# Router spread over eight heads, scatters moved under the next projections, values and first scores moved among the query chunks, LN2 normalised by ScalarE

## The chip, the cores and the metric

One core of a Trainium2 chip runs the whole program. The metric is the device time of one execution in microseconds (us). The engines are PE (TensorE), DVE (VectorE), ACT (ScalarE) and POOL (GpSimd); SP issues most of the DMAs. Each engine runs its own instructions in the order written and waits on semaphores for the others.

## The reference

Eight batch elements of 512 tokens, width 256, go through one adaLN block:

```python
h = layernorm(x) * (1 + ca) + sa
x = x + ga * attention(h)            # RoPE, 16 query heads, 4 key/value heads of 128, causal
h = layernorm(x) * (1 + cb) + sb     # "LN2"
y = sum over the 2 chosen of 15 experts of swiglu(h) * softmax weight, + shared swiglu(h)
x = x + gb * y
```

The scales and shifts are rows of `silu(c) @ wmod`, one set for each batch element.

## The kernel before

Part one runs over the batch elements b = 0 to 7. Every product in it is made of three fp16 matmuls (hi by hi, hi by lo, lo by hi, `split_product`), so ACT writes a hi half of each operand and DVE the lo half. For each b there is a `project_phase` and an `attention`, written out for each engine.

**project_phase(b).** 20 chunks n of 128 columns: chunks 0 to 3 are the keys, 4 to 19 the queries of heads 0 to 15 (for b > 0 the first four are made at the end of the attention before). `project(b, n)` makes a chunk on PE (six matmuls of 512 columns); DVE multiplies it by the two rotation tables (`rot_products`, L887 and L890); SP swaps its halves by two DMAs (`swap_halves`); POOL adds up (`rope_sum`, L525); ACT casts (`rot_hi`, L655); DVE takes the rest (`rot_lo`, L895), four chunks later, as the buffers have four slots. Among the chunks stand, for b > 0, `project_out` of the element before (one head's output projection, twelve matmuls of 256 columns), and on DVE the first layernorm of the next element (L786, L800, L807). After the chunks stand the four value tiles (`project_v`, `values_hi`, `values_lo` L900), the scores of heads 0 to 2 (partly), `residual` of the element before (L933) and the last four `rot_lo`.

**attention(b).** At step h, PE makes scores of head h+3, transposes the probabilities of head h+1 (`transpose_p`, L1330) and makes probabilities by values of head h (`attend`). DVE takes row maxima (L908), lo halves of the transposed probabilities (L919) and of the head (L924), and 1/sum (L913); ACT casts (L676), exponentials (L669) and the head's hi half (L681); POOL multiplies the probabilities by 1/sum (`normalise`, L535). From step 13 on PE projects chunks 0 to 3 of the next element in place of scores.

**Element b-1 behind attention(b).** At steps 0 to 2 DVE takes the LN2 statistics of element b-1 and `normalise`s it (L814, four tiles); POOL finishes the row (`modulate`); at steps 4 and 5 it is transposed; at 6 come the logits, at 7 softmax and the top two (`router_choice`), at 8 the marks of the chosen experts (`router_marks`, ending with `hot16`, L1049), at 9 PE counts rows (`count`) and DVE works out destination rows (`expert_rows`, `router_rows`, ending with `idxs`, L1073). At steps 10 to 15 POOL scatters the element's rows to their experts by eight indirect DMAs (`scatter`, L541).

Parts two and three (experts over row tiles, then the sum) follow when all eight are done.

Of the kernel before, what the change touches and what calls it, by code (L numbers as in the profile page):

```python
# [7 lines left out]
def adaln_moe_kernel(nc, x, c_t, wmod, wqkv_t, wo_t, gate_t, w13_t, w2_t, rope, tabc, tokc, out):  # L8
# [61 lines left out]
    with ctx:  # L70
# [52 lines left out]
        vare = sb("vare", [128, TT], fp32, p1)  # L123
        cst = sb("cst", [128, 2, TT], fp32, p1)
# [89 lines left out]
        xn_set = sem("xn_set")  # L214

# [57 lines left out]
        LN2_AT, LN1_AT, SCATTER_AT = 4, 10, 10  # L273
# [33 lines left out]

        def chunk_bank(n):
            return n % 3 if n < 6 else 5 + n % 3
# [164 lines left out]
        def _(pool):  # L474
# [80 lines left out]
            def project_phase(b):  # L555

                for n in range(NKV - 1 if b > 0 else 0, NQK):
                    rope_sum(b, n)
                    if n == 4 and b + 1 < B:
                        inverse_std(ln1_s(b + 1))  # L560
                    if n == 16:
                        normalise(b, 0)
                if b > 0:
                    x_add(b - 1, 0)
                normalise(b, 1)
                if b > 0:
                    x_add(b - 1, 1)
                normalise(b, 2)

            def attention(b):  # L570

                for h in range(NH):
                    if h + AHEAD < NH:
                        normalise(b, h + AHEAD)
                    if b > 0:
                        if h == 0:
                            inverse_std(ln2_s(b - 1))
                        if h == 2 and b > 1:
# [3 lines left out]
                        if h == SCATTER_AT:  # L582
                            begin_scatter(b - 1)
                        for j in {10: (0,), 11: (1,), 12: (2,), 13: (3, 4), 14: (5, 6), 15: (7,)}.get(h, ()):
                            scatter(j)
# [7 lines left out]
            for b in range(B):  # L593
                project_phase(b)
                attention(b)
            end_scatter(B - 2)
# [36 lines left out]
        def _(act):  # L633
# [23 lines left out]
            def values_hi(b, m):  # L657
                act.wait_ge(v_product, b * TT + (m + 1))
                nc.scalar.activation(v_hi[:, m, :], ps[:, chunk_bank(NQK + m), :], ACT.Copy,
                                     scale=1.0 / WSCALE).then_inc(v_hi_set, 1)  # L660
# [22 lines left out]

            def router_exps(b):
                act.wait_ge(route_step, b * ROUTE + 2)
                for i in range(TT):
                    nc.scalar.activation(ex[:, i, 0:E], lg[:, i, 0:E], ACT.Exp, bias=lsum[:, 0, i:i + 1],
                                         accum_out=lsum[:, 1, i:i + 1]).then_inc(logits_exp, 1)

            def project_phase(b):  # L690

                for n in range(17):
                    rot_hi(b, n)
                    if n == 13:
                        exps(b, 0)
                exps(b, 1)
                values_hi(b, 0)
                rot_hi(b, 17)
                values_hi(b, 1)
                rot_hi(b, 18)  # L700
                values_hi(b, 2)
                exps(b, 2)
                rot_hi(b, 19)
                values_hi(b, 3)
                transposed_p(b, 0)

            def attention(b):

                for h in range(NH):
# [58 lines left out]
        def _(dve):  # L768
# [41 lines left out]
            def normalise(b, i):  # L810

                dve.wait_ge(mean_var, ln2_s(b) + 1)
                dve.wait_ge(rstd_set, ln2_s(b) + 1)
# [84 lines left out]
            def values_lo(b, m):  # L898
                dve.wait_ge(v_hi_set, b * TT + (m + 1))
                nc.vector.scalar_tensor_tensor(v_lo[:, m, :], ps[:, chunk_bank(NQK + m), :], 1.0 / WSCALE, v_hi[:, m, :],  # L900
# [36 lines left out]
            def project_phase(b):  # L937

                for n in range(NKV - 1 if b > 0 else 0, NQK):
                    if n >= RSLOTS:  # L940
                        rot_lo(b, n - RSLOTS)
                    rot_products(b, n)
# [9 lines left out]
                    if n == 16:  # L952
                        maxima(b, 0)
                    if n == 18:
                        inverse(b, 0)
                    if n == 19:
                        maxima(b, 1)
                if b > 0:
                    residual(b - 1)
                rot_lo(b, 16)  # L960
                values_lo(b, 0)
                inverse(b, 1)
                rot_lo(b, 17)
                values_lo(b, 1)
                rot_lo(b, 18)
                values_lo(b, 2)
                maxima(b, 2)
                rot_lo(b, 19)
                values_lo(b, 3)
                inverse(b, 2)  # L970
                transposed_p(b, 0)

            def attention(b):

                before, after = b > 0, b + 1 < B
                for h in range(NH):
# [15 lines left out]
                    if before:  # L992
# [3 lines left out]
                        if h in (1, 2):  # L996
                            normalise(b - 1, 2 * h - 2)
                            normalise(b - 1, 2 * h - 1)
                        if h == LN2_AT + 2:
                            router_logits(b - 1)  # L1000
                        if h == LN2_AT + 3:
                            router_choice(b - 1)
                        if h == LN2_AT + 4:
                            router_marks(b - 1)
                        if h == LN2_AT + 5:
                            expert_rows(b - 1)
                            router_rows(b - 1)
                    if after:
# [10 lines left out]
            def router_choice(b):  # L1019
# [10 lines left out]
                last.then_inc(route_step, 1)  # L1030
                dve.wait_ge(route_step, b * ROUTE + 5)
# [5 lines left out]
            def router_marks(b):  # L1037
                dve.wait_ge(route_step, b * ROUTE + 6)
                carrier()
                for k in range(2):  # L1040
                    for i in range(TT):
                        last = nc.vector.match_replace(out=rep[:, k, i, 0:22], in_to_replace=mx8[:, k, i, :],
                                                       in_values=prob[:, i, 0:22], imm_value=-2.0)
                last.then_inc(route_step, 1)
# [17 lines left out]
            def router_rows(b):  # L1062
# [3 lines left out]
                nc.vector.tensor_reduce(posf[:, :, :], posa[:, 0:2, :, :], AX.X, ALU.add).then_inc(dest_step, 1)  # L1066
                dve.wait_ge(dest_step, b * 5 + 5)
# [41 lines left out]
            router_marks(B - 1)  # L1109
            expert_rows(B - 1)  # L1110
            router_rows(B - 1)
            dve.wait_ge(running_counts, B + 1)
# [118 lines left out]
        def _(pe):  # L1231
# [24 lines left out]

            def project(b, n):
# [3 lines left out]
                if 3 <= n < 6 or n >= 9:  # L1261
                    pe.wait_ge(rope_products, b * NQK + n - 2)
                if n == 6 and b > 0:
                    pe.wait_ge(probs_t_lo, b * NH * PTB)
                if n in (7, 8) and b > 0:
                    pe.wait_ge(head_lo_set, b * NH + n - 8)
# [7 lines left out]
            def project_v(b, m):  # L1274

                if m < 3:
                    pe.wait_ge(rope_products, b * NQK + NQK - 2 + m)
                else:
                    pe.wait_ge(v_lo_set, b * TT + m - 2)
                t = slice(m * 128, (m + 1) * 128)  # L1280
                for k in range(KK):
                    last = split_product(ps[:, chunk_bank(NQK + m), :], hT_hi[:, k, t], hT_lo[:, k, t],
# [33 lines left out]
            def transpose_p(b, h):  # L1316
# [5 lines left out]
                for j in (0, 1, 3, 2):  # L1322
# [3 lines left out]
                    if h == 0 and j == 2:  # L1326
                        pe.wait_ge(v_lo_set, b * TT + 2)
# [7 lines left out]
            def attend(b, h):  # L1335
# [4 lines left out]
                else:  # L1340
                    pe.wait_ge(v_lo_set, b * TT + TT)
                vs = bass.ds(h // GRP * HD, HD)
# [8 lines left out]
            def project_phase(b):  # L1351

                for n in range(NKV if b > 0 else 0, NQK):
                    if b > 0:
                        project_out(b - 1, n - NKV)
                    project(b, n)
                    if n == 15:
                        scores(b, 0)
                    if n == 18:
                        scores(b, 1)  # L1360
                project_v(b, 0)
                project_v(b, 1)
                scores(b, 2)
                project_v(b, 2)
                transpose_p(b, 0)
                project_v(b, 3)

            def attention(b):

                before, after = b > 0, b + 1 < B  # L1370
                for h in range(NH):
# [7 lines left out]
                    if ln2 or ln1 or before and h in (LN2_AT + 2, LN2_AT + 5):  # L1379
# [7 lines left out]
                    if before and h == LN2_AT + 5:  # L1387
# [5 lines left out]
                    if before and h == LN2_AT + 6:  # L1393
# [155 lines left out]
```

## Time and profile before

| what | value |
|---|---|
| device time, median of 3 runs | 1542.56 us (1540.34 to 1543.39) |
| the profiled execution, its own time | 1543.03 us |
| its span in the trace | 1541.4 us |
| PE busy | 1318.2 us (86%) |
| DVE busy | 1318.8 us (86%) |
| ACT busy | 783.7 us (51%) |
| POOL busy | 857.4 us (56%) |
| shares of the chain that ended last | PE 37%, DVE 30%, ACT 11%, issue 11%, POOL 7% |

Busy is the union of an engine's instructions; a PE busy time is modelled, since matmuls overlap. The chain follows the last instruction back to whatever released each step. 1.6 us of the execution lie outside the span.

### The profile page before, as it was taken

The page shows a single profiled execution, that of the slowest core. Times are in us where ns is not written, and L with a number is a line of the kernel's source. Part 1 is how long each engine was busy: PE and PEld are TensorE (multiplying, and loading weights), DVE is VectorE, ACT ScalarE, POOL GpSimd, SP SyncE. Part 2 cuts the span into 40 slices and gives each one's busy share as a digit, 9 for nine tenths or more (in the row PEclk, how much of TensorE's full clock was granted, in tenths as well). Part 3 has the DMA queues.
Part 4 walks back from the last instruction along what each step waited for, and adds up shares of the span by engine and source line. Part 5 has one row for each costly group of instructions (what it writes and reads, how often), then busy time and mean ns, then how long its engine had stood idle before and what let it go on. Part 6 is the DMA issues. An engine that isn't in the chain of part 4 may idle for free.

```text
span 1541.4 us, 29609 instructions
## 1 busy us (share of the span) xinstructions
PE 1318.2 (86%) x9791; PEld 900.5 (58%) x9791; DVE 1318.8 (86%) x3096; ACT 783.7 (51%) x2179; POOL 857.4 (56%) x1058
## 2 busy tenths in 40 slices
PE   3479998999889898989998899889998529999960
PEld 0136665666566565656665666666565418888850
DVE  5698898889988988998899889987787468999968
ACT  3147626743773476257526743773486234444430
POOL 0365457566756665576557576756675040156555
PEclk7799999999999999999999999999999859999985
DMA  6530040123003210411140033004231163244437
GB/s 229 170 76 1 19 100 22 32 76 90 29 8 101 62 32 21 103 44 32 54 96 18 32 84 83 25 5 111 52 138 30 58 192 93 82 130 125 128 102 269
DMA packets 78640, 121.32 MB, mean 79 GB/s; under 512 B 11695, under 2 KB 49714, under 8 KB 77372
## 3 DMA queue, kind: packets, MB, share of 16 engines
q1 hardware_dynamic: 66588, 96.18, 22.9%
q0 software_dynamic: 7680, 19.06, 3.7%
q10 hardware_dynamic: 4224, 4.19, 0.8%
q8 instruction: 82, 1.34, 0.4%
q14 instruction: 66, 0.54, 0.1%
HBM read 49.96 MB, written 29.57 MB: 52 GB/s over the span
## 4 chain that ended last, share of the span: by engine, by line
PE 37%; DVE 30%; ACT 11%; issue 11%; POOL 7%; DMA 2%; POOLq 1%; SPq 1%; DVEq 0%
PE ps L1234 10%; PE ps L1236 9%; PE ps L1235 9%; ACT pr L669 6%; PE ps L1330 5%; DVE qk_lo L895 5%; POOL results L621 5%; DVE negm L908 4%; DVE turn L890 3%; ACT pt_hi L676 3%; DVE pt_lo L919 2%; DVE rt L887 2%; ACT qk_hi L681 1%; DVE v_lo L900 1%; POOL carry L362 1%
## 5 line engine op out<-in xcount | busy, mean ns | idle before, releaser
L535 POOL TENSOR_TENSOR pr<-pr,rinv 128x512 f32<-128x512 f32 (+3 forms) x512 | 360.7, 734 | 257.0 <-DVE rinv L913 257.0
L669 ACT ACTIVATE pr<-ps,negm 128x512 f32<-128x512 f32 (+3 forms) x512 | 268.9, 540 | 111.8 <-DVE negm L908 111.5
L525 POOL TENSOR_TENSOR rt<-rt 128x512 f32<-128x512 f32 x160 | 216.4, 1360 | 188.6 <-DMA rt<-turn 188.0
L676 ACT ACTIVATE pt_hi<-ps 128x512 f16<-128x512 f32 (+1 forms) x384 | 174.8, 528 | 117.6 <-PE ps L1330 116.7
L655 ACT CAST qk_hi<-rt 128x512 f16<-128x512 f32 x160 | 98.8, 622 | 251.3 <-POOL rt L525 251.3
L919 DVE SCALAR_TENSOR_TENSOR pt_lo<-ps,pt_hi 128x512 f16<-128x512 f32 (+1 forms) x384 | 215.1, 593 | 10.2 <-ACT pt_hi L676 4.9
L908 DVE TENSOR_REDUCE negm<-ps 128x1 f32<-128x512 f32 (+3 forms) x512 | 221.8, 478 | 0.0
L1234 PE MATMUL ps<-qk_hi 128*128 128x512 f16 (+3 forms) x512 | 155.2, 303 | 48.4 <-ACT pr L669 43.8
L1330 PE MATMUL ps<-ident,pr 128*128 128x128 f32 x1280 | 163.5, 274 | 18.3 <-DVE pt_lo L919 13.8
L895 DVE TENSOR_TENSOR qk_lo<-rt,qk_hi 128x512 f16<-128x512 f32 x160 | 144.7, 904 | 26.6 <-ACT qk_hi L655 26.6
L1330 PEld LDWEIGHTS ps<-ident,pr 128*128 128x128 f32 x1280 | 139.3, 141 | 27.6 <-issue 15.3
L1234 PE MATMUL ps<-pt_hi,v_hi 128*128 128x512 f16 (+3 forms) x512 | 153.9, 301 | 0.0
L1235 PE MATMUL ps<-pt_lo,v_hi 128*128 128x512 f16 (+3 forms) x512 | 153.9, 301 | 0.0
L1236 PE MATMUL ps<-qk_hi,qk_lo 128*128 128x512 f16 (+3 forms) x512 | 153.4, 300 | 0.0
L1235 PE MATMUL ps<-qk_lo,qk_hi 128*128 128x512 f16 (+3 forms) x512 | 153.3, 299 | 0.0
L1236 PE MATMUL ps<-pt_hi,v_lo 128*128 128x512 f16 (+3 forms) x512 | 147.3, 300 | 0.0
L1234 PE MATMUL ps<-hT_hi,wqkv_hi 128*128 128x512 f16 x320 | 123.5, 386 | 26.6 <-DVE turn L890 25.1
L924 DVE SCALAR_TENSOR_TENSOR qk_lo<-ps,qk_hi 128x512 f16<-128x512 f32 x128 | 88.0, 688 | 66.0 <-ACT qk_hi L681 66.0
L1235 PE MATMUL ps<-wo_lo,qk_hi 128*128 128x256 f16 x512 | 139.6, 273 | 0.0
L1236 PE MATMUL ps<-wo_hi,qk_lo 128*128 128x256 f16 x512 | 139.6, 273 | 0.0
L1234 PE MATMUL ps<-wo_hi,qk_hi 128*128 128x256 f16 x512 | 139.6, 273 | 0.0
L887 DVE TENSOR_TENSOR rt<-ps,ropes 128x512 f32<-128x512 f32 x160 | 110.4, 690 | 25.4 <-PE ps L1236 13.6
(196 smaller groups left out, 3166.9 us busy)
## 6 DMA issues: line engine op xcount, KB each, us to landing
rt<-turn SPq DMA_DIRECT2D x320, 128.0 KB, 2.3
xt<-expert_in SPq DMA_DIRECT2D x80, 130.0 KB, 2.1
yk<-results SPq DMA_DIRECT2D x16, 512.0 KB, 6.5
stage<-w_t SPq DMA_DIRECT2D x4, 1408.0 KB
expert_in<-hm_b SPq DMA_DIRECT2D x8, 512.0 KB, 5.3
xt<-expert_in SPq DMA_DIRECT2D x32, 128.0 KB, 2.1
out<-yo ACTq DMA_DIRECT2D x8, 512.0 KB, 5.3
xs<-x SPq DMA_DIRECT2D x1, 3584.0 KB, 13.0
```

Of the source, the lines that this page charges most:

```text
L525: nc.gpsimd.tensor_tensor(rt1[:, r, :], rt1[:, r, :], rt2[:, r, :], ALU.subtract).then_inc(qk_rotated, 1)
L535: last = nc.gpsimd.tensor_tensor(p, p, rinv[:, slot, i:i + 1].to_broadcast([128, w]), ALU.mult)
L669: nc.scalar.activation(pr[:, slot, P_AT[i]:P_AT[i] + w], ps[:, bank, col:col + w], ACT.Exp, bias=negm[:, slot, i:i + 1], accum_out=rsum[:, ...
L676: nc.scalar.activation(pt_hi[:, h % 2, at:at + w], ps[:, bank, 0:w], ACT.Copy, scale=PSCALE).then_inc(probs_t_hi, 1)
L887: nc.vector.tensor_tensor(rt1[:, r, :], ps[:, chunk_bank(n), :], ropes[:, 0, :], ALU.mult)
L895: nc.vector.tensor_tensor(qk_lo[:, n, :], rt1[:, n % RSLOTS, :], qk_hi[:, n, :], ALU.subtract).then_inc(qk_lo_set, 1)
L908: nc.vector.tensor_reduce(negm[:, slot, i:i + 1], ps[:, bank, col:col + 128 * (i + 1)], AX.X, ALU.max, negate=True).then_inc(max_ready, 1)
L919: nc.vector.scalar_tensor_tensor(pt_lo[:, h % 2, at:at + w], ps[:, bank, 0:w], PSCALE, pt_hi[:, h % 2, at:at + w], ALU.mult, ALU.subtract) ...
L1234: nc.tensor.matmul(dst, a_hi, b_hi, start=first, stop=False, skip_group_check=True)
L1235: nc.tensor.matmul(dst, a_hi, b_lo, start=False, stop=False, skip_group_check=True)
L1236: return nc.tensor.matmul(dst, a_lo, b_hi, start=False, stop=last, skip_group_check=True)
L1330: last = nc.tensor.transpose(ps[:, bank, col + (i - j) * 128:col + (i - j + 1) * 128], pr[:, h % GRP, at:at + 128], ident[:, :])
```

## The change

**Router.** Logits stay at step 6. Choice goes to step 8, the copies after it (`router_weights`) to 9, the two halves of the marks to 10 and 11, the comparison that gives `hot16` (`router_hot`) to 12, PE's count and `expert_rows` to 13, `router_rows` to 14, the last part with `idxs` (`router_idxs`) to 15. **Scatters** of an element go from steps 10 to 15 into the next project_phase, one after each `rope_sum` of n = 3 to 10; those of element 6 follow attention(7). **Values and scores.** `project_v` 0 to 3 follow chunks 6, 8, 10 and 12, scores of heads 0 to 2 chunks 11, 14 and 17, with their exponentials, maxima and sums; `residual` comes before chunk 18; from chunk 6 on the three banks 5 to 7 are handed out over chunks and value tiles together. The `rot_lo` of chunks 16 to 19 go to attention steps 1, 2, 3 and 7, the `rot_hi` of 18 and 19 to steps 0 and 1. POOL's `normalise` of heads 0 and 1 and `x_add` move up among the chunks; PE projects out one head earlier. **LN2.** DVE's four `normalise` instructions become four of ACT at the ends of steps 1 and 2, computing x·rstd + shift; POOL makes the shift with two small instructions more.

```diff
-        LN2_AT, LN1_AT, SCATTER_AT = 4, 10, 10
+        LN2_AT, LN1_AT, COUNT_AT = 4, 10, 13
+        V_AT = {6: 0, 8: 1, 10: 2, 12: 3}
+        S_AT = {11: 0, 14: 1, 17: 2}
+        ROT_AT = {1: 16, 2: 17, 3: 18, 7: 19}
...
+            def mean_shift(b):
+                nc.gpsimd.tensor_scalar(nmean[:, :], mv[:, :, 0], -1.0, 1.0, ALU.mult, ALU.mult).then_inc(mean_negated, 1)
+                pool.wait_ge(mean_negated, b + 1)
+                pool.wait_ge(rstd_set, ln2_s(b) + 1)
+                nc.gpsimd.tensor_tensor(shift[:, :], nmean[:, :], rstd[:, :], ALU.mult).then_inc(shift_set, 1)
...
             def project_phase(b):
+                if b > 1:
+                    begin_scatter(b - 2)
                 for n in range(NKV - 1 if b > 0 else 0, NQK):
                     rope_sum(b, n)
+                    if b > 1 and 0 <= n - 3 < 2 * TT:
+                        scatter(n - 3)
...
-                    if n == 16:
+                    if n == 12:
                         normalise(b, 0)
-                if b > 0:
-                    x_add(b - 1, 0)
-                normalise(b, 1)
-                if b > 0:
-                    x_add(b - 1, 1)
+                    if n == 15:
+                        normalise(b, 1)
+                    if b > 0 and n in (17, 18):
+                        x_add(b - 1, n - 17)
                 normalise(b, 2)
...
+            def normalise(b, i):
+                act.wait_ge(rstd_set, ln2_s(b) + 1)
+                act.wait_ge(shift_set, b + 1)
+                nc.scalar.activation(xn[:, i, :], xs[:, b * TT + i, :], ACT.Identity, bias=shift[:, i:i + 1],
+                                     scale=rstd[:, i:i + 1]).then_inc(xn_set, 1)
...
-                for n in range(17):
+                for n in range(NQK - 2):
                     rot_hi(b, n)
-                    if n == 13:
-                        exps(b, 0)
...
+                    if n + 2 in V_AT:
+                        values_hi(b, V_AT[n + 2])
+                    if n + 2 in S_AT:
+                        exps(b, S_AT[n + 2])
                 transposed_p(b, 0)
...
+                    if b > 0 and h in (1, 2):
+                        normalise(b - 1, 2 * h - 2)
+                        normalise(b - 1, 2 * h - 1)
+                    if h < 2:
+                        rot_hi(b, NQK - 2 + h)
...
-                nc.vector.tensor_scalar(xn[:, i, :], xs[:, b * TT + i, :], mv[:, i, 0:1], rstd[:, i:i + 1],
-                                        ALU.subtract, ALU.mult).then_inc(xn_set, 1)
...
+                    if n == 18 and b > 0:
+                        residual(b - 1)
                     rot_products(b, n)
...
+                    if n - 1 in V_AT:
+                        values_lo(b, V_AT[n - 1])
+                    if n in S_AT:
+                        maxima(b, S_AT[n])
+                    if n - 1 in S_AT:
+                        inverse(b, S_AT[n - 1])
                 transposed_p(b, 0)
...
+            def unit_free(b, q):
+                if q >= 3:
+                    n, m = UNITS[q - 3]
+                    if m is None:
+                        pe.wait_ge(rope_products, b * NQK + n + 1)
+                    else:
+                        pe.wait_ge(v_lo_set, b * TT + m + 1)
...
                 for n in range(NKV if b > 0 else 0, NQK):
                     if b > 0:
-                        project_out(b - 1, n - NKV)
+                        for h in (0, 1) if n == NKV else (n - NKV + 1,):
+                            if h < NH:
+                                project_out(b - 1, h)
                     project(b, n)
...
+                    if n in V_AT:
+                        project_v(b, V_AT[n])
+                    if n in S_AT:
+                        scores(b, S_AT[n])
                 transpose_p(b, 0)
-                project_v(b, 3)
```

## Rows read from the trace of the kernel before

**Rows 1.** Windows: batch 3 by stage; length, busy PE, PEld, DVE, ACT, POOL.

```profile
476.00:541.30 65.30, 60.62 (x418) 38.89 (x417) 61.59 (x107) 24.90 (x62) 41.23 (x37) 1.00 0.33 80
541.30:609.40 68.10, 62.57 (x512) 43.13 (x510) 61.54 (x169) 51.07 (x157) 42.26 (x62) 1.00 0.07 22
609.40:619.80 10.40, 10.40 (x72) 6.53 (x71) 7.68 (x15) 4.37 (x9) 6.39 (x8) 1.00 0.27 78
```

**Rows 2.** Windows: chunks 4 to 19 and what follows, batches 3 and 0.

```profile
479.10:521.50 42.40, 42.40 (x297) 28.10 (x295) 40.81 (x68) 11.21 (x23) 22.98 (x19) 1.00 0.41 97
521.50:541.30 19.80, 15.12 (x101) 8.59 (x100) 17.79 (x34) 13.08 (x38) 15.48 (x17) 1.00 0.12 28
...
58.00:100.10 42.10, 22.77 (x100) 9.69 (x101) 40.48 (x69) 11.22 (x24) 21.70 (x18) 0.84 0.38 88
100.10:118.60 18.50, 15.16 (x101) 8.72 (x100) 16.19 (x32) 13.08 (x38) 13.01 (x15) 1.00 0.19 44
```

**Rows 3.** Timeline of PE among the chunks: start, length, instruction.

```profile
480.48 0.27 PE L1234 MATMUL ps<-wo_hi,qk_hi 128*128 128x256 f16 x1
...
481.79 0.38 PE L1234 MATMUL ps<-hT_hi,wqkv_hi 128*128 128x512 f16 x1
...
483.09 0.27 PE L1234 MATMUL ps<-wo_hi,qk_hi 128*128 128x256 f16 x1
```

**Rows 4.** Timeline of PE in a plain head of batch 0.

```profile
133.75 1.26 PE L1330 MATMUL ps<-ident,pr 128*128 128x128 f32 x10
134.85 0.38 PE L1234 MATMUL ps<-pt_hi,v_hi 128*128 128x512 f16 x1
...
138.73 1.26 PE L1330 MATMUL ps<-ident,pr 128*128 128x128 f32 x10
```

**Rows 5.** Timeline of ACT in that head; in brackets the idle time before.

```profile
134.40 1.36 ACT L676 ACTIVATE pt_hi<-ps 128x512 f16<-128x512 f32 x3 [1.09 <-PE ps L1330]
...
137.67 0.52 ACT L669 ACTIVATE pr<-ps,negm 128x256 f32<-128x256 f32 x1
```

**Rows 6.** Timeline of DVE after chunk 19 of batch 3.

```profile
522.71 1.68 DVE L908 TENSOR_REDUCE negm<-ps 128x1 f32<-128x512 f32 x4
524.31 1.22 DVE L933 SCALAR_TENSOR_TENSOR xn<-ps,rows_b 128x1024 f32<-128x1024 f32 x1
...
526.95 0.68 DVE L900 SCALAR_TENSOR_TENSOR v_lo<-ps,v_hi 128x512 f16<-128x512 f32 x1
```

**Rows 7.** Timeline of DVE in attention of batch 2.

```profile
401.87 0.68 DVE L924 SCALAR_TENSOR_TENSOR qk_lo<-ps,qk_hi 128x512 f16<-128x512 f32 x1
...
402.55 1.44 DVE L814 TENSOR_SCALAR xn<-xs,mv,rstd 128x256 f32<-128x256 f32 x2
...
407.02 0.68 DVE L924 SCALAR_TENSOR_TENSOR qk_lo<-ps,qk_hi 128x512 f16<-128x512 f32 x1
...
433.20 0.69 DVE L924 SCALAR_TENSOR_TENSOR qk_lo<-ps,qk_hi 128x512 f16<-128x512 f32 x1 [0.88 <-ACT qk_hi L681]
...
434.79 0.18 DVE L1022 RECIPROCAL lsum<-lsum 128x4 f32<-128x4 f32 x1 [0.82 <-ACT ex L687]
...
439.90 0.68 DVE L924 SCALAR_TENSOR_TENSOR qk_lo<-ps,qk_hi 128x512 f16<-128x512 f32 x1
...
442.14 0.83 DVE L1049 TENSOR_SCALAR hot<-rep 128x60 f16<-128x60 f32 x1
...
446.62 0.68 DVE L924 SCALAR_TENSOR_TENSOR qk_lo<-ps,qk_hi 128x512 f16<-128x512 f32 x1
...
454.01 0.68 DVE L924 SCALAR_TENSOR_TENSOR qk_lo<-ps,qk_hi 128x512 f16<-128x512 f32 x1
```

**Rows 8.** Timeline of POOL in the first of these heads.

```profile
402.72 2.88 POOL L535 TENSOR_TENSOR pr<-pr,rinv 128x512 f32<-128x512 f32 x4 [1.60 <-DVE rinv L913]
```

**Rows 9.** Single lines over the span: shortest, median and longest in ns.

```profile
L895 DVE TENSOR_TENSOR qk_lo<-rt,qk_hi x160: 659/684/2472, 56.8 to 1109.7; 128x512 f16<-128x512 f32 x160
...
L541 POOL DMA_INDIRECT expert_in<-hm_b,idxs x64: 956/985/2437, 315.0 to 1252.6; - x64
```

More of the change, by code:

```diff
@@ L123, in adaln_moe_kernel @@
         vare = sb("vare", [128, TT], fp32, p1)
+        nmean = sb("nmean", [128, TT], fp32, p1)
+        shift = sb("shift", [128, TT], fp32, p1)
         cst = sb("cst", [128, 2, TT], fp32, p1)
@@ L306, in ln2_n, with value_bank @@
             return min(2 * b + 2, 2 * B - 1)
+        V_AT = {6: 0, 8: 1, 10: 2, 12: 3}
+        S_AT = {11: 0, 14: 1, 17: 2}
+        ROT_AT = {1: 16, 2: 17, 3: 18, 7: 19}
+        UNITS = []
+        for n in range(6, NQK):
+            UNITS.append((n, None))
+            if n in V_AT:
+                UNITS.append((None, V_AT[n]))
+        Q_POS = {n: q for q, (n, m) in enumerate(UNITS) if m is None}
+        V_POS = {m: q for q, (n, m) in enumerate(UNITS) if m is not None}
         def chunk_bank(n):
-            return n % 3 if n < 6 else 5 + n % 3
+            return n % 3 if n < 6 else 5 + Q_POS[n] % 3
+        def value_bank(m):
+            return 5 + V_POS[m] % 3
         def ln1_s(b):
@@ L581, in attention @@
                             modulate(b - 1, h - 2)
[L582 to L585, printed above, removed]
                     if b + 1 < B:
@@ L595, in _ @@
                 attention(b)
+            begin_scatter(B - 2)
+            for j in range(2 * TT):
+                scatter(j)
             end_scatter(B - 2)
@@ L995, in attention @@
                             statistics(ln2_s(b - 1), (b - 1) * TT)
-                        if h in (1, 2):
-                            normalise(b - 1, 2 * h - 2)
-                            normalise(b - 1, 2 * h - 1)
                         if h == LN2_AT + 2:
                             router_logits(b - 1)
-                        if h == LN2_AT + 3:
+                        if h == COUNT_AT - 5:
                             router_choice(b - 1)
-                        if h == LN2_AT + 4:
-                            router_marks(b - 1)
-                        if h == LN2_AT + 5:
+                        if h == COUNT_AT - 4:
+                            router_weights(b - 1)
+                        if h == COUNT_AT - 3:
+                            router_marks(b - 1, 0)
+                        if h == COUNT_AT - 2:
+                            router_marks(b - 1, 1)
+                        if h == COUNT_AT - 1:
+                            router_hot(b - 1)
+                        if h == COUNT_AT:
                             expert_rows(b - 1)
+                        if h == COUNT_AT + 1:
                             router_rows(b - 1)
+                        if h == COUNT_AT + 2:
+                            router_idxs(b - 1)
+                    if h in ROT_AT:
+                        rot_lo(b, ROT_AT[h])
                     if after:
@@ L1035, in router_choice, with router_marks, router_hot @@
                 nc.vector.tensor_copy(wtp[:, :, :], rep[:, 0, :, 0:2].rearrange("p t k -> p k t")).then_inc(route_step, 1)
[L1037 to L1044, printed above, removed]
+            def router_marks(b, k):
+                if k == 0:
+                    dve.wait_ge(route_step, b * ROUTE + 6)
+                    carrier()
+                for i in range(TT):
+                    last = nc.vector.match_replace(out=rep[:, k, i, 0:22], in_to_replace=mx8[:, k, i, :],
+                                                   in_values=prob[:, i, 0:22], imm_value=-2.0)
+                if k == 1:
+                    last.then_inc(route_step, 1)
+            def router_hot(b):
                 dve.wait_ge(route_step, b * ROUTE + 7)
@@ L1255, in rows_transpose @@
                 last.then_inc(rows_transposed, 1)
+            def unit_free(b, q):
[5 more added lines that the diff above has]
+                        pe.wait_ge(v_lo_set, b * TT + m + 1)
+                elif q == 0 and b > 0:
+                    pe.wait_ge(probs_t_lo, b * NH * PTB)
+                elif b > 0:
+                    pe.wait_ge(head_lo_set, b * NH + q - 2)
             def project(b, n):
@@ L1378, in attention @@
                         transpose_p(b, h + 1)
-                    if ln2 or ln1 or before and h in (LN2_AT + 2, LN2_AT + 5):
+                    if ln2 or ln1 or before and h in (LN2_AT + 2, COUNT_AT):
                         pe.wait_ge(head_lo_set, b * NH + h)
@@ L1386, in attention @@
                         logits(b - 1)
-                    if before and h == LN2_AT + 5:
+                    if before and h == COUNT_AT:
                         count(b - 1)
@@ L1392, in attention @@
                         pe.wait_ge(route_step, (b - 1) * ROUTE + 1)
-                    if before and h == LN2_AT + 6:
+                    if before and h == COUNT_AT + 1:
                         pe.wait_ge(running_counts, b + 1)
```

72 lines of the change are left out of this document (19 added, 53 removed).

## The prediction, written before the changed kernel was run

> **What bounds the kernel now.** I first cut one batch into stages [rows 1] (batches 1 to 7 repeat within about a microsecond). In each stage see how little idle time is left to PE and DVE, and that they lose it in different places. From step 0 to step 12 of attention 68.1 us pass, PE has work in 62.6, DVE in 61.5. Over the last three steps PE never rests (10.4 of 10.4). From there to the first head of the next batch 65.3 us pass, with PE at 60.6 and DVE at 61.6.
>
> The last stage, cut again [rows 2], shows where its idle time lies: while chunks 4 to 19 run PE is busy 42.40 of 42.40 us and DVE 40.81; in the 19.8 us behind them PE falls to 15.1, and DVE (17.8) sets the pace. Batch 0 has no output projections, so there DVE bounds the chunks (40.5 of 42.1).
>
> The timeline of single heads gives the rest. A plain head repeats in 138.73 - 133.75 = 4.98 us [rows 4]; ACT waits 1.09 us of it for PE's transposes [rows 5], which wait for ACT's last exponential to free a bank. A head with two normalise instructions takes 407.02 - 401.87 = 5.15 us; 1.44 of it is normalise, so DVE's own work is 3.71 [rows 7]. A head therefore takes about max(4.98, 3.71 + extra), and 1.27 us of extra DVE work are free in it. The three router heads take 6.70, 6.72 and 7.39 us (starts of L924) [rows 7]: each has some 3 us of extra work and overruns the free space.
>
> **The change part by part.**
>
> *Router, steps 0 to 12.* The first router head has 6.70 - 3.71 = 3.0 us of extra; 0.82 of it is a wait for ACT [rows 7], which goes, as the exponentials are a head old at step 8; choice and copies share the other 2.2, 1.1 each. The second has 3.0 too: hot16 with its neighbours some 1.6 (0.83 of it L1049) [rows 7], so the marks 1.4, 0.7 a half. The four pieces at steps 8 to 11 fit into 1.27. The two router heads without a transposition fall to 4.98; the third stands beside a row transposition (eight small transposes on PE, where ten take 1.10 us [rows 4], so 0.9 for both heads, 0.45 each): 5.43. Saving 20.81 - 15.39 = 5.4 us a batch. Bounds: 0 if DVE work only moves, 5.4 if all fits.
>
> *LN2 normalise.* Two heads of 5.15 fall to 4.98: 0.3 us. ACT gets four instructions instead. Its nearest row is the 128x256 exponential, 0.52 us [rows 5]; two take 0.9 to 1.04 and lie behind the last exponential, in the 1.09 us for which ACT waits anyway. Step 1 has a rot_hi there too (0.5): 0.4 us beyond the cover. If the two new POOL instructions finish late, ACT's queue stands, with pt_hi and the next exponentials behind it, and PE waits for those; by my estimate they end a few tenths before ACT comes: I add 0.4 us for that (bounds 0 and 1.5).
>
> *rot_lo at steps 1, 2, 3, 7.* 0.68 us alone, up to 2.47 [rows 9]. It starts right behind 1/sum, where normalise started (402.55), and POOL's multiplication begins only at 402.72 [rows 8]; so I take 0.68, inside 1.27, for nothing. If that cover went, every us is paid in full.
>
> Steps 0 to 12 together: -5.4 - 0.3 + 0.4 + 0.4 = -4.9, 63.2 us.
>
> *Steps 13 to 15.* PE was full and gets the count. Hot16 ends about 1.4 us after head 12's lo half. By estimate PE ends attend(12) some 1.9 us before that lo half is done (exponentials, cast and L924, 0.6 us each, stand between), then has 1.30 of project and 1.10 of transposes to do [rows 3, 4], so it arrives some 0.5 us after the lo half and waits 0.9; the count of fourteen small matmuls is another 0.9. Together +1.8 (bounds 0, and 2.4 = 7.39 - 4.98, all that the third router head now loses [rows 7]). Rows and idxs fall into steps without maxima, where DVE has 7.68 of 10.4 [rows 1]; some delay of chunk 2 may be left, in the next sum.
>
> *Chunk stage.* PE's own sum: an output projection 1.31, a chunk 1.30, so a value tile 1.30 [rows 3]; attend and scores 3.88 together, scores a bit over half, 2.1 [rows 4]. Chunk 3 1.3, 16 x 1.31, 16 x 1.30, 4 x 1.30, three scores 6.3, then two transposes, scores and attend 6.1: 60.7 us without a wait (60.0 if scores of 1.85 wait for nothing). DVE's 61.6 loses four rot_lo (0.66 to 2.47 each [rows 9], taken as 1 us) and gets idxs (1 us): 58.6. Value lo halves (0.68 each), one set of maxima (1.68) and residual (1.22) only move from the stretch behind into the chunks [rows 6]. Two engines that near to full meet with some friction: 1.0 us. So 65.3 to 61.7, -3.6 (bounds 0, if DVE keeps the pace, and -5.3).
>
> The scatters add 8 x 0.985 us to POOL [rows 9]. POOL is busy 23.0 of 42.4 there [rows 2], about 11.5 in the half that gets them; 19.4 of some 26 us is still room, and a sum is needed by DVE only four chunks later, so nothing. POOL waits ahead of them for idxs, which DVE has written before it starts chunk 2, so no sum waits behind. After attention(7) the last eight lie beside sixteen output projections, 21 us of PE.
>
> *Batch 0.* The 18.5 us behind the chunks become 6.1 + 1.3 (cast and lo half), DVE's chunks get 2.7 + 1.7, and the four rot_lo fit in plain heads: -6.7; with friction -6.
>
> *Sum.* 7 x (-4.9 + 1.8 - 3.6) - 6 = -53. The profiled execution took 1543.03 us, 1.6 over its span, so 1490. It lies 0.5 above the median of the runs, which I leave out.
>
> **A rule against it.** The longest rot_lo took 2472 ns, the shortest 659, for the same shape [rows 9]: beside POOL's work this instruction is slowed. The Trainium skill (SBUF — State Buffer, Who interferes with whom) says that a DVE instruction with two SBUF inputs and a GpSimd instruction that reads SBUF exclude each other, and that issue order decides which of them blocks. By that rule the order at the end of a head is all that matters, and the trace has it in the change's favour: normalise starts at 402.55 [rows 7], POOL's four strips behind it at 402.72, and they then take 2.88 us [rows 8]. That the order turns where rot_lo stands is the first rival.
>
> **The rivals.**
>
> 1. *POOL goes first* (0.15). Each rot_lo in attention waits for POOL's first strip, 512 of 1280 columns of 2.88, 1.15 us. Then extra is 1.83, the head 5.54, +0.56 over four heads and eight batches: +18, 1508. For it: the 2472. Against it: the order of starts [rows 7, 8].
> 2. *The chunk stage doesn't shrink* (0.13). DVE is at 40.8 of 42.4 there and gets about 6 us more in it, while POOL's two normalise and x_add move up among the rot_lo: if DVE then sets the pace, the 3.6 and the 6 are gone: 1490 + 25 + 6 = 1521. Against it: in batch 3 PE has no gap in it now.
> 3. *All fits* (0.07): heads -5.7, steps 13 to 15 +0.9, chunks -5.3, batch 0 -7: -78, 1465.
> 4. *Slower: the scatters choke the rotation* (0.07). POOL works them between the sums. Six batches have 26 - 11.5 = 14.5 us of room for eight; the 53 us are eaten at 8.8 beyond it, so from (14.5 + 8.8) / 8 = 2.9 us a scatter on. At 3.5: 6 x 13.5 = 81 us, 1571. For it: one took 2.437; against it: the median is 985 [rows 9].
> 5. *Nothing moves* (0.03): another wait takes the place of each, 1543.
>
> **The numbers.** The forecast has 0.55, its own range 1478 to 1502. 1466 to 1518 holds it, the first rival, and the second and third where they come only in part: about 8 in 10. Faster by over 0.2% (3 us, about what a measurement can tell from no change): 0.55 + 0.15 + 0.13 + 0.07 = 0.90; within it 0.03; slower 0.07.
>
> **What would show it.** Right: steps 7 to 9 at 5.0 to 5.4 us each; the stretch behind chunk 19 at 7 to 9 us, the chunk stage at 61 to 63; L814 gone from DVE and no wait of ACT for shift over 0.5 us; PE waiting about 1 us for L1049 at step 13. Wrong: heads 1, 2, 3, 7 over 5.4 with rot_lo over 1.3 us (rival 1); a wait of PE on L890 or L900 in each chunk (rival 2); POOL's sums late behind L541, and DVE waiting for ACT's rot_hi (rival 4). The prediction fails most easily if DVE becomes the bound of the chunks, since I count nothing for how unevenly work falls on single chunks.

## The result and the profile after

The changed kernel takes 1506.03 us (median of four runs, 1503.74 to 1507.68) where the kernel before took 1541.45 on the same chip: a ratio of 0.977 [0.976, 0.979]. That is 35 us less, not 53. The profiled execution has a span of 1506.0 us.

I cut it at the ends of the heads' lo halves on DVE (L949 now), as the stages of [rows 1, 2] are cut. Windows of batch 3, columns as in [rows 1]: length, busy PE, PEld, DVE, ACT, POOL, then the granted clock, DMA share, GB/s. First the three stages, then the chunk stage from chunk 4 on in three pieces (chunks 4 to 11, 11 to 19, what follows), then a stretch of 4.2 us that is explained below.

```profile
464.80:529.20 64.40, 61.97 (x422) 40.24 (x420) 57.34 (x108) 24.12 (x61) 44.26 (x41) 0.97 0.39 95
529.20:594.40 65.20, 62.26 (x497) 42.78 (x496) 57.15 (x157) 52.82 (x163) 43.93 (x65) 1.00 0.07 19
594.40:605.30 10.90, 10.90 (x85) 6.89 (x84) 9.62 (x24) 4.44 (x9) 3.48 (x5) 1.00 0.11 26
...
468.70:495.00 26.30, 24.01 (x146) 14.61 (x145) 23.06 (x41) 6.43 (x11) 20.14 (x19) 0.94 0.46 117
495.00:522.40 27.40, 27.40 (x197) 18.42 (x196) 24.11 (x44) 11.79 (x34) 17.73 (x18) 1.00 0.30 73
522.30:529.20 6.90, 6.76 (x53) 4.31 (x52) 6.58 (x14) 5.39 (x16) 5.22 (x5) 1.00 0.33 77
...
489.80:494.00 4.20, 4.20 (x19) 2.46 (x18) 2.75 (x5) 1.11 (x2) 2.25 (x2) 0.59 0.47 124
```

Against [rows 1, 2]: the stretch behind chunk 19 went from 19.8 to 6.9 us, as it was meant to. But the chunks grew: the whole stage, 65.8 us before by this cut ([rows 1] begins half a microsecond later), takes 64.4, where 61.7 was forecast. Attention to step 12 fell from 68.1 to 65.2, where 63.2 was forecast. Steps 12 to 15 rose by 0.5 in batches 1 to 6 and fell by 1.5 in batch 7. Over the whole program, up to the last head (the rest kept its 347 us):

| part | forecast, us | measured, us |
|---|---|---|
| steps 0 to 12, batches 1 to 7 | -34 | -21.7 |
| steps 12 to 15 | +13 | +1.3 |
| chunk stage, batches 1 to 7 | -25 | -12.5 |
| batch 0 | -6 | -2.8 |
| sum | -53 | -35.6 |

Two things stand out. The chunk stage isn't the same in all batches: 61.0 us in batch 1, which has no scatters yet, 60.3 in batch 7, which has no layernorm work for a next batch, and 62.8 to 65.5 between. And step 0 to 1, 5.6 us before, is now 6.5 to 8.1.

The waits of PE name both. First before, then after: releaser, us in total, times, longest.

```profile
PE ps L1234 <- ACT pr L669: 43.8, 44, 3.1
PE ps L1416 <- DVE hot L1049: 22.6, 8, 14.5
...
PE ps L1330 <- DVE v_lo L900: 2.5, 4, 0.7
PE ps L1330 <- POOL pr L535: 2.0, 1, 2.0
```

```profile
PE ps L1455 <- DVE hot L1076: 15.7, 2, 14.5
PE ps L1267 <- DVE v_lo L925: 15.0, 9, 2.6
PE ps L1371 <- POOL pr L559: 11.8, 8, 2.0
...
PE ps L1267 <- ACT pr L696: 5.5, 14, 2.2
```

The waits for exponentials went from 43.8 to 5.5 us and those for hot16 by 7. In their place stand two new ones: for the value tiles' lo halves (15.0) and for POOL's normalise (11.8).

**The first new wait.** PE's timeline between chunk 10 and the value tile behind it in batch 3, then DVE's; in brackets the idle time before an instruction and its releaser.

```profile
486.50 0.38 PE L1269 MATMUL ps<-hT_hi,wqkv_lo 128*128 128x512 f16 x1
489.17 0.39 PE L1267 MATMUL ps<-wqkv_hi,hT_hi 128*128 128x512 f16 x1 [2.29 <-DVE v_lo L925]
...
489.83 0.60 PE L1267 MATMUL ps<-wqkv_hi,hT_hi 128*128 128x512 f16 x1
```

```profile
485.83 0.69 DVE L912 TENSOR_TENSOR rt<-ps,ropes 128x512 f32<-128x512 f32 x1
486.44 0.68 DVE L915 TENSOR_TENSOR turn<-ps,ropes 128x512 f32<-128x512 f32 x1
487.04 1.08 DVE L839 SCALAR_TENSOR_TENSOR hm_a<-xn,rstd,rows_a 128x256 f32<-128x256 f32 x1
488.04 0.47 DVE L832 SCALAR_TENSOR_TENSOR xn<-xs,mv,rows_a 128x256 f32<-128x256 f32 x1
488.43 0.68 DVE L925 SCALAR_TENSOR_TENSOR v_lo<-ps,v_hi 128x512 f16<-128x512 f32 x1
...
494.95 0.69 DVE L912 TENSOR_TENSOR rt<-ps,ropes 128x512 f32<-128x512 f32 x1 [2.39 <-PE ps L1269]
```

Value tiles now share a ring of three banks with the chunks. A tile's bank is free for PE only after its lo half. PE's instruction at 489.17 is value tile 2, whose bank holds tile 1; the lo half of that stands on DVE behind the products of chunk 9 (L912, L915) and the layernorm work of the next batch (L839, L832), though ACT had finished its cast at 482.85 (below). PE stands 2.29 us for it. Soon after, its matmuls take 0.60 us instead of 0.38: the granted clock is 0.59 from 489.8 to 494.0, most of it at 1.2 GHz, where it was full before PE stood. That costs another 4.2 x 0.41 = 1.7 us, and DVE in turn waits 2.39 for PE. In batches 2 to 6 the longest wait of this kind is 2.0 to 2.5 us, and the clock fell behind four of these five; in batch 1 it is 0.5.

**The second.** POOL's timeline at the start of attention of batch 3 (head 0 ends at 529.2), and ACT's (its first line is the cast spoken of above).

```profile
526.29 1.26 POOL L530 TENSOR_TENSOR xs<-xs,xn 128x512 f32<-128x512 f32 x1
527.52 1.27 POOL L549 TENSOR_TENSOR rt<-rt 128x512 f32<-128x512 f32 x1
528.74 5.46 POOL L559 TENSOR_TENSOR pr<-pr,rinv 128x512 f32<-128x512 f32 x8
...
535.76 0.20 POOL L524 TENSOR_TENSOR shift<-nmean,rstd 128x4 f32<-128x4 f32 x1
536.55 3.11 POOL L559 TENSOR_TENSOR pr<-pr,rinv 128x512 f32<-128x512 f32 x4 [0.59 <-DVE rinv L938]
```

```profile
482.26 0.59 ACT L686 ACTIVATE v_hi<-ps 128x512 f16<-128x512 f32 x1
...
532.24 1.36 ACT L703 ACTIVATE pt_hi<-ps 128x512 f16<-128x512 f32 x3 [2.75 <-PE ps L1371]
...
536.05 1.09 ACT L715 ACTIVATE xn<-xs,shift,rstd 128x256 f32<-128x256 f32 x2
```

The eight strips from 528.74 are normalise of heads 2 and 3. Head 2's stands last in POOL's order, behind both x_add and the sum of chunk 19. That was so before too, but then 19.8 us behind chunk 19 covered it, and now 6.9 do: its transposes are late, and ACT waits 2.75 us for them. The two ACTIVATE for LN2 take 1.09 us and wait for nothing: shift was written at 535.96.

**What went as forecast** is seen in DVE's timeline of the same attention: the lo half of a rotation in a head, and the ends of three heads with router work.

```profile
536.39 0.66 DVE L920 TENSOR_TENSOR qk_lo<-rt,qk_hi 128x512 f16<-128x512 f32 x1
...
567.45 0.69 DVE L949 SCALAR_TENSOR_TENSOR qk_lo<-ps,qk_hi 128x512 f16<-128x512 f32 x1 [0.88 <-ACT qk_hi L708]
...
572.43 0.69 DVE L949 SCALAR_TENSOR_TENSOR qk_lo<-ps,qk_hi 128x512 f16<-128x512 f32 x1 [0.50 <-ACT qk_hi L708]
...
577.92 0.68 DVE L949 SCALAR_TENSOR_TENSOR qk_lo<-ps,qk_hi 128x512 f16<-128x512 f32 x1
...
583.32 0.69 DVE L949 SCALAR_TENSOR_TENSOR qk_lo<-ps,qk_hi 128x512 f16<-128x512 f32 x1 [0.71 <-ACT qk_hi L708]
```

rot_lo begins 0.16 us ahead of POOL's strips at 536.55 and takes 0.66 us. The router heads of [rows 7], 6.70, 6.72 and 7.39 us, are 4.98, 5.49 and 5.40.

The second of them holds the choice and stays half a microsecond above the forecast's 4.98. POOL's strips there, then DVE's product that makes the router's probabilities (the same instruction before, over the span: min, median and max ns):

```profile
573.28 2.75 POOL L559 TENSOR_TENSOR pr<-pr,rinv 128x512 f32<-128x512 f32 x4 [1.87 <-DVE rinv L938]
573.30 1.10 DVE L1046 TENSOR_TENSOR prob<-ex,lsum 128x60 f32<-128x60 f32 x1
...
L1024 DVE TENSOR_TENSOR prob<-ex,lsum x8: 220/220/222, 292.0 to 1236.8; 128x60 f32<-128x60 f32 x8
```

This product took 0.22 us where it stood before. Now it is recorded 0.02 us behind POOL's first strip, which takes 1.04, and it takes 1.10 us, in all seven attentions with a router.

### The profile page after: what moved, and what is told of

It reads as the page before. It is cut to its first block, busy times and chain, and to the rows that moved or that the text cites. A ratio compares the mean times of both kernels' runs of the same rounds, so it can differ in the third digit from the quotient of the medians.

```text
span 1506.0 us, 29631 instructions
## 1 busy us (share of the span) xinstructions
PE 1321.7 (88%) x9791; PEld 905.4 (60%) x9791; DVE 1279.1 (85%) x3068; ACT 791.5 (53%) x2207; POOL 863.7 (57%) x1072
## 4 chain that ended last, share of the span: by engine, by line
PE 44%; DVE 16%; POOL 14%; issue 13%; ACT 7%; DMA 4%; SPq 1%; POOLq 1%; DVEq 0%
PE ps L1267 13%; PE ps L1269 12%; PE ps L1268 12%; PE ps L1371 5%; POOL results L648 5%; POOL pr L559 4%; ACT pr L696 3%; DVE qk_lo L920 2%; DVE turn L915 2%; DMA rt<-turn 2%; ACT pt_hi L703 2%; POOL rt L549 2%; DVE rt L912 1%; PE ps L1286 1%; DVE negm L933 1%
## 5 line engine op out<-in xcount | busy, mean ns | idle before, releaser
L559 POOL TENSOR_TENSOR pr<-pr,rinv 128x512 f32<-128x512 f32 (+3 forms) x512 | 365.4, 745 | 179.1 <-DVE rinv L938 179.1
L549 POOL TENSOR_TENSOR rt<-rt 128x512 f32<-128x512 f32 x160 | 209.6, 1313 | 230.4 <-DMA rt<-turn 229.7
L1371 PE MATMUL ps<-ident,pr 128*128 128x128 f32 x1280 | 164.0, 275 | 18.0 <-POOL pr L559 11.8
L920 DVE TENSOR_TENSOR qk_lo<-rt,qk_hi 128x512 f16<-128x512 f32 x160 | 143.2, 895 | 12.5 <-ACT qk_hi L682 12.5
L949 DVE SCALAR_TENSOR_TENSOR qk_lo<-ps,qk_hi 128x512 f16<-128x512 f32 x128 | 88.5, 691 | 75.5 <-ACT qk_hi L708 75.5
L912 DVE TENSOR_TENSOR rt<-ps,ropes 128x512 f32<-128x512 f32 x160 | 110.3, 689 | 47.5 <-PE ps L1269 39.6
```

The source lines that it names most:

```text
L549: nc.gpsimd.tensor_tensor(rt1[:, r, :], rt1[:, r, :], rt2[:, r, :], ALU.subtract).then_inc(qk_rotated, 1)
L559: last = nc.gpsimd.tensor_tensor(p, p, rinv[:, slot, i:i + 1].to_broadcast([128, w]), ALU.mult)
L912: nc.vector.tensor_tensor(rt1[:, r, :], ps[:, chunk_bank(n), :], ropes[:, 0, :], ALU.mult)
L920: nc.vector.tensor_tensor(qk_lo[:, n, :], rt1[:, n % RSLOTS, :], qk_hi[:, n, :], ALU.subtract).then_inc(qk_lo_set, 1)
L1371: last = nc.tensor.transpose(ps[:, bank, col + (i - j) * 128:col + (i - j + 1) * 128], pr[:, h % GRP, at:at + 128], ident[:, :])
```

## The experiments

My theory after this: the forecast's gains are there, and two orders of work give part back, the value lo half on DVE and normalise of head 2 on POOL. The rivals: the scatters among the sums are the loss, or DVE is simply too full in the chunks. Ratios are to the kernel before, run on the same chip.

**e1_router**: the router's spread and the scatters' new place, alone.

```diff
-                        if h == LN2_AT + 4:
-                            router_marks(b - 1)
+                        if h == COUNT_AT - 4:
+                            router_weights(b - 1)
+                        if h == COUNT_AT - 3:
+                            router_marks(b - 1, 0)
...
+                    if b > 1 and 0 <= n - 3 < 2 * TT:
+                        scatter(n - 3)
```

> Router spread and scatters moved, on the kernel before; LN2, values, scores and the last rotations as before. Theory (the parts act in different places and add up): heads 8 to 10 fall from 20.8 us together to about 16, as in the changed kernel, the steps 13 to 15 rise by 0.5, and the scatters among the chunks cost 0 to 2 us in batches 2 to 7: 7 x -4.4 + 6 x 1 = -25 us, so about 1517. Rival (the gain belongs to the combination, since DVE work only moves): under 10 us of gain, over 1531.

1519.13 us, 0.987 [0.985, 0.989]: as the theory has it. Steps 0 to 12 take 63.2 us in each batch from 1 to 6, 4.9 less, where the router's own term was 5.4, and steps 12 to 15 10.9. The chunk stage rises to between 66.9 and 67.8 in batches 2 to 6, 0.8 to 2.5 more, so the scatters aren't free there; in batch 7, which has scatters but no layernorm work for a next batch, it stays at 64.2.

**e2_ln2**: LN2 normalised by ACT, alone.

```diff
+                    if b > 0 and h in (1, 2):
+                        normalise(b - 1, 2 * h - 2)
+                        normalise(b - 1, 2 * h - 1)
...
-                nc.vector.tensor_scalar(xn[:, i, :], xs[:, b * TT + i, :], mv[:, i, 0:1], rstd[:, i:i + 1],
-                                        ALU.subtract, ALU.mult).then_inc(xn_set, 1)
```

> LN2 normalised by ScalarE, on the kernel before, nothing else changed. Theory: two heads of 5.15 us fall to ACT's and PE's 5.0, at the most 0.3 us a batch: -2 us, 1540 (1538 to 1543). Rival (ACT sits in the loop of a head, so its two instructions at steps 1 and 2 lengthen it): +0.5 us at each of two steps, +7 us, 1548.

1539.17 us, 0.999 [0.998, 1.000]. It is worth no more than the 0.4 us a batch by which steps 0 to 12 shrink.

**e3_values**: values, first scores, residual and the last rotations moved, alone.

```diff
+        V_AT = {6: 0, 8: 1, 10: 2, 12: 3}
+        S_AT = {11: 0, 14: 1, 17: 2}
+        ROT_AT = {1: 16, 2: 17, 3: 18, 7: 19}
...
+                    if h in ROT_AT:
+                        rot_lo(b, ROT_AT[h])
```

> Values, first scores, residual, POOL's normalise and x_add and the last four rotations moved, on the kernel before; router, scatters and LN2 normalise as before. Theory: the stretch from the last head to the first head of the next batch falls from 65.1 to about 61 us, as in batch 1 of the changed kernel, which has no scatters there; head 1 loses 1.3 us as POOL's normalise of head 2 comes late, and the rotations at steps 1, 2 and 7 meet full heads and cost 0.6 each: 7 x (-4.1 + 1.3 + 1.8) - 3 = -10 us, 1531. Rival (the chunks are bound by DVE whatever stands there): no gain or a loss, 1541 or more.

1540.85 us, 1.000 [0.999, 1.001]: I was wrong here. The chunk stage is 60.3 to 62.6, about as expected, but steps 0 to 12 rise to between 70.2 and 73.4. Part is step 0 to 1 (6.6 to 8.6 us). The rest is rot_lo in heads that are still full: 6.0 us each at steps 1 to 2 and 2 to 3, beside DVE's own normalise, and 7.3 beside the router's choice. Before, these heads took 5.15 and 6.69, so a rot_lo costs 0.8 and 0.6 there. So its cover in the heads is room that the other two parts make. The three parts alone give 21 + 1 less and nothing; together 35.

**e4_late**: the eight scatters at chunks 11 to 18 instead of 3 to 10.

```diff
-                    if b > 1 and 0 <= n - 3 < 2 * TT:
-                        scatter(n - 3)
+                    if b > 1 and 0 <= n - 11 < 2 * TT:
+                        scatter(n - 11)
```

> The changed kernel with the eight scatters after the sums of chunks 11 to 18 in place of 3 to 10. Theory (the scatters slow DVE just where it also has the next layernorm and the value halves, and PE waits there for a bank that DVE frees late): chunks 4 to 11 fall from 26.3 us to about 23.3 in batches 2 to 6, as in batch 1, and chunks 11 to 19 stay at PE's 27.4: 5 x -2.8 = -14 us, 1492. Rival (a scatter costs the same wherever it stands): chunks 4 to 11 fall and chunks 11 to 19 grow by as much, 1506.

1530.62 us, 0.994 [0.992, 0.996]: both theories wrong. In batches 2 to 6 chunks 4 to 11 do fall, from between 24.3 and 26.5 us to between 22.8 and 23.5. But chunks 11 to 19, some 27.4 in the changed kernel, rise to 31.9 to 33.6. Windows of batch 3: chunks 4 to 11, then 11 to 19.

```profile
470.30:493.80 23.50, 22.31 (x146) 13.92 (x144) 21.14 (x40) 6.73 (x11) 12.22 (x11) 1.00 0.39 89
493.80:527.40 33.60, 28.19 (x195) 18.97 (x194) 31.82 (x44) 11.72 (x34) 23.88 (x23) 0.95 0.31 81
```

DVE is busy 31.8 us there, but with stretched instructions. Its timeline, POOL's beside it, and PE's wait:

```profile
519.33 4.96 DVE L920 TENSOR_TENSOR qk_lo<-rt,qk_hi 128x512 f16<-128x512 f32 x1
524.22 1.21 DVE L958 SCALAR_TENSOR_TENSOR xn<-ps,rows_b 128x1024 f32<-128x1024 f32 x1
```

```profile
518.76 0.98 POOL L565 DMA_INDIRECT expert_in<-hm_b,idxs  x1 [0.17 <-issue]
519.78 2.75 POOL L559 TENSOR_TENSOR pr<-pr,rinv 128x512 f32<-128x512 f32 x4
522.49 1.25 POOL L549 TENSOR_TENSOR rt<-rt 128x512 f32<-128x512 f32 x1
```

```profile
PE ps L1371 <- DVE xn L958: 5.4, 1, 5.4
```

One rot_lo takes 4.96 us: it begins while a scatter runs and ends 0.55 us after the five POOL instructions that follow it without a gap. Residual (L958) stands behind it on DVE, and PE waits 5.4 us for that.

**e5_vlo**: the value lo half ahead of the rotation products and the layernorm work.

```diff
+                    if n - 1 in V_AT:
+                        values_lo(b, V_AT[n - 1])
                     if n == 18 and b > 0:
                         residual(b - 1)
                     rot_products(b, n)
...
-                    if n - 1 in V_AT:
-                        values_lo(b, V_AT[n - 1])
```

> The changed kernel with each value tile's lo half ahead of the next chunk's rotation products and of the layernorm work, in place of behind them. Theory (in batches 2 to 6 PE waits 2.3 us for a bank that DVE frees late, and DVE then waits 2.4 us for PE): the wait goes and chunks 4 to 11 fall from 26.3 us to 24: 5 x -2.3 = -12 us, 1494. Rival (DVE's own 23.0 us and the slowed rotations set that stretch): -3 us at the most, 1503 or more.

1486.57 us, 0.964 [0.962, 0.966], 19.5 less than the change: the theory held, by more than it asked for. The chunk stage takes 60.3 to 62.1 us, scatters and all. Here the waits of PE:

```profile
PE ps L1371 <- POOL pr L559: 13.0, 8, 2.8
...
PE ps L1267 <- DVE v_lo L925: 0.6, 1, 0.6
```

In batch 3 the stage falls from 64.4 to 60.3; of these 4.1 us the wait was 2.3 and the clock 1.7. The expectation had only the waits: over the seven stages, 18.4 us less in the profiled executions, 6.8 are clock. Batch 0 gains too: its head 0 ends at 112.3 instead of 115.4. Steps 0 to 1 give some 3 us back: PE's waits for POOL there rise from 11.8 to 13.0 us, and the clock fell behind three of them in place of one.

**e6_pool**: POOL's normalise of head 2 right behind sum 18, both x_add ahead of that.

```diff
-                    if b > 0 and n in (17, 18):
-                        x_add(b - 1, n - 17)
-                normalise(b, 2)
+                    if b > 0 and n == 17:
+                        x_add(b - 1, 0)
+                        x_add(b - 1, 1)
+                    if n == 18:
+                        normalise(b, 2)
```

> The changed kernel with POOL's two x_add together after the sum of chunk 17 and its normalise of head 2 after the sum of chunk 18, ahead of that of chunk 19. Theory (step 0 to 1 takes 6.5 to 8.1 us in place of 5.6, because PE's transposes of head 2 wait for that normalise): the first interval falls to 5.6, 7 x -1.4 = -10 us, 1496. Rival (the transposes are late for another reason, or the sum of chunk 19 is then late and costs as much at step 3): under 3 us, 1503 or more.

1494.18 us, 0.969 [0.968, 0.971], 11.9 less than the change. Step 0 to 1 is 5.6 us in every batch again, and steps 0 to 12 are 9.8 us less over seven batches (63.6 to 63.8 each, 62.6 in batch 7). Of PE's two new waits only this one went:

```profile
PE ps L1269 <- DVE v_lo L927: 15.1, 9, 3.4
...
PE ps L1373 <- POOL pr L559: 0.4, 1, 0.4
```

The chunk stages are 4.0 us less too. That isn't shown to be the edit's: 3.4 of it are clock, which fell in two of the seven stages here and in four in the changed kernel's profile, behind waits of about the same lengths.

**e7_all**: both.

> The two edits before together. If they act in different places, the sum of both: -22 us, 1484. If both only shift the same wait, no better than the better one, 1494.

1476.92 us, 0.958 [0.956, 0.959]: 29 less than the change, where the two add to 31, so they are separate losses. It is the fastest of all. Its chunk stage of batch 3 and its waits:

```profile
453.30:513.50 60.20, 60.06 (x421) 39.59 (x420) 55.57 (x107) 24.24 (x61) 45.70 (x44) 1.00 0.41 101
```

```profile
PE ps L1269 <- DVE v_lo L927: 0.9, 1, 0.9
PE ps L1373 <- POOL pr L559: 0.4, 1, 0.4
```

PE now has work in 60.06 of 60.20 us of the chunk stage: it is the bound there.

**e8_rot**: the lo halves of chunks 16 and 17 back behind chunk 19.

```diff
-        ROT_AT = {1: 16, 2: 17, 3: 18, 7: 19}
+        ROT_AT = {3: 18, 7: 19}
...
+                rot_lo(b, 16)
+                rot_lo(b, 17)
                 transposed_p(b, 0)
```

> The changed kernel with the lo halves of chunks 16 and 17 back behind chunk 19, in place of attention steps 1 and 2. Theory (in the heads they were free, since they start before POOL's multiplication and fit beside DVE's 3.7 us; behind the chunks DVE sets the pace): 0.7 to 1.6 us each in eight batches, 1517 to 1525; steps 1 and 2 stay at 5.3 and 5.0. Rival (they cost the heads as much as the chunks, being DVE work either way): 1506.

1503.56 us, 0.976 [0.973, 0.978], no different from the change: the theory's loss didn't come. The stretch behind chunk 19 grows by 1.2 us (6.9 to 8.1), but in that time POOL gets on with normalise of head 2, and step 0 to 1 falls to between 5.6 and 5.9. Steps 1 to 3 keep 5.3 and 5.0 us with or without rot_lo, so for DVE it was free there. For POOL it wasn't. POOL's strips at step 1 of batch 3 here, and a wait of PE in the changed kernel that is gone here:

```profile
535.63 2.75 POOL L559 TENSOR_TENSOR pr<-pr,rinv 128x512 f32<-128x512 f32 x4 [0.59 <-DVE rinv L938]
```

```profile
PE ps L1286 <- POOL hm_b L543: 2.1, 7, 0.3
```

Behind a rot_lo the strips take 3.11 us at both steps in all batches, without it 2.75. The rows that POOL then finishes (hm_b) come later, PE waits for them at step 3, and step 3 to 4 takes 5.83 us in the changed kernel and 5.48 here. Time gained ahead of a late POOL is lost again at the first reader of its result.

## Why the forecast was right in sign and too large

The bound views were right: ACT's exponentials and the router heads were what PE and DVE waited for, and both went. The sign held, and 1506 lies within 1466 to 1518, though above the forecast's own 1478 to 1502. The mechanism was right in most parts; the size was wrong in several terms. The two that the experiments bear out, POOL's order and the value tiles' bank, are waits for which the forecast counted little or nothing.

- *Router, -5.4 a batch.* Nearly: -4.9 in e1_router. That its 63.2 us equal the forecast's sum is chance, since that sum has LN2 and the covers in it too. The missing 0.5 is the head of the choice, 5.49 for 4.98. I gave choice 1.1 us of DVE; it takes 1.7 there (573.12 to 574.81), because its product now meets POOL's strip and grows from 0.22 to 1.10 us. This is read from the timelines; no run isolates it.
- *LN2, -0.3, and 0.4 for a late shift.* The first is right (e2_ln2), and so is the 0.4 for rot_hi at step 1: step 1 to 2 is 4.91 in e2_ln2 and 5.3 with it. The late shift was given to the wrong instruction. ACT doesn't wait for it in the changed kernel. What POOL has late is normalise of head 2. It was hidden by the stretch behind chunk 19, and the change takes 13 us of that away; I counted the gain and not what lost its cover. The step that failed is "I add 0.4 us for that": POOL's lateness measured 1.4 us a batch (9.8 / 7 in e6_pool).
- *rot_lo in the heads for nothing.* Right for DVE as long as it begins ahead of POOL's strips (0.66 us at 536.39) and the head has room; e3_values shows the price without that room, 0.6 to 0.8 a head. I left out what POOL pays, 0.36 us for each, and that costs 0.35 a batch at step 3 (e8_rot). Rival 1, POOL first, is out for rot_lo, though its 1508 is close to the 1506 measured: heads 1, 2 and 7 take 5.3, 5.0 and 5.0 us with 0.66 each, head 3 5.83 with 1.04. Its mechanism struck the router's product.
- *Steps 13 to 15, +1.8.* Too much: +0.5 in batches 1 to 6. There PE doesn't wait for hot16 at all (10.90 busy of 10.90), so the estimate of when PE arrives was off by the whole 0.9, and the small matmuls cost less than the other 0.9. Only in batch 7, which has no chunks of a next batch to project, it waits 1.1.
- *Chunk stage, -3.6.* This is the larger miss. The step that failed: value lo halves "only move from the stretch behind into the chunks". I counted their 0.68 us on DVE and not what their lateness holds: one of three banks. It measured 2.3 us of wait and 1.7 of clock in batch 3, 15 us of waits in all, and 19.5 by e5_vlo with batch 0. Where it hardly bites, the sum was good: 61.0 in batch 1, 60.3 to 62.1 in e5_vlo with a mean of 60.7, against PE's own 60.7 without a wait. The 1.0 for friction then isn't needed. Rival 2, DVE too full to shrink the stage, is out: in e7_all the same DVE work fits into 60.2 us with PE full.
- *The scatters, nothing.* Not quite: with the router's spread alone they add 0.8 to 2.5 us to the chunk stage in batches 2 to 6 (e1_router), and beside the value tiles they make the lo half later: in these batches PE waits 2.0 to 2.5 us for it, 0.7 to 1.6 in e3_values, which has no scatters there. With the lo half early, they cost at most 1.8 (60.3 to 62.1). Rival 4 asked for 2.9 us a scatter; their median stays 0.99.
- *Batch 0, -6.* Half: -2.8; e5_vlo gives it another 3.

That the forecast of 1490 lies near the change with DVE's order mended (1486.57) is luck: with both orders mended it is 1476.92, under the forecast's own range. Rival 3's "all fits", 1465, lies below the best that ran.

What stays open: why rot_lo stands behind five POOL instructions in e4_late, when elsewhere it mostly stands behind one. No run isolates it. Nor is it shown why the clock falls behind some of PE's waits of the same length and not behind others.

## What to carry to other kernels

When work is moved into a full stage, its own duration is the smaller part of its price: ask which buffer it holds until it ends, and put the instruction that frees a shared bank first on its engine, ahead of work that nobody waits for. Do the same sum for every queue that the move reorders; here one order on POOL was worth 12 us and one on DVE 19.5. Look also at what the neighbour engine runs at the new place: the router's product took five times as long there. Parts that are worth nothing alone can be worth much together where one makes the room that the other needs, so judge them together too.

## What the runs showed of the hardware

The lo half of a rotation reads two tiles of SBUF. Its shape never changes, but its time does. By form, after: min, median and max ns; then the scatter.

```profile
L920 DVE TENSOR_TENSOR qk_lo<-rt,qk_hi x160: 652/682/2408, 56.7 to 1124.2; 128x512 f16<-128x512 f32 x160
```

```profile
L565 POOL DMA_INDIRECT expert_in<-hm_b,idxs x64: 957/987/2439, 332.1 to 1216.9; - x64
```

Where POOL is idle as it begins, it takes 651 to 694 ns in every run. Where it is slowed, it ends some 0.55 us after the end of a POOL instruction. In the changed kernel 63 are slowed. 58 of them end so after the two-input instruction that they met, 29 of these though another followed it without a gap; the other five began beside a scatter and end so after the sum behind it. In e4_late eight stand behind all five POOL instructions that follow each other without a gap, four of them begun beside a scatter. Most rot_lo that met a scatter weren't slowed at all (11 of 16 in the changed kernel).

Of the Trainium skill's rule (SBUF — State Buffer, Who interferes with whom), that issue order decides who blocks, the heads are an example in both directions: rot_lo first, 0.66 us, and POOL's strips 3.11 instead of 2.75; the router's product second by 0.02 us, 1.10 us instead of 0.22. The 4.96 us of e4_late are not: it was recorded as begun 0.45 us before POOL's strips and still stood behind all of them. The measurement decides: being recorded first doesn't make DVE first, where a scatter runs as it begins.

PE that stood for 2.29 us came back to a granted clock of 0.59 from 489.8 to 494.0: this wait in a full stage cost nearly twice its length. It isn't so each time. Behind the longest waits for value lo halves in batches 2 to 6 the clock fell after four of five (2.0 to 2.5 us) in the changed kernel, and after two of five (1.5 to 2.6 us) in e6_pool.
